# Strassen layers: T1 in place, T3 from T2, products reordered, weight bits first in the load queue, weight sums S2 and S4 on VectorE

**Profile.** How to read it: one execution, slowest core, us unless ns; L and a number is a source line. 1 busy time by engine, 2 the same in 40 slices (tenths; PEclk the granted TensorE clock), 3 DMA queues, 4 the chain that set the end, 5 groups by cost and what they waited for, 6 DMA issues and landing times.

```text
span 1655.6 us, 21306 instructions; the slowest of 8 cores (1643.8 to 1655.6 us)
## 1 busy us (share of the span) xinstructions
PE 1529.0 (92%) x7170; PEld 689.2 (42%) x7184; DVE 1051.8 (64%) x1500; ACT 418.1 (25%) x525; POOL 382.3 (23%) x134
## 2 busy tenths in 40 slices
PE   2999899999988999999997599999999999999688
PEld 1444344444433444444443144444344444444233
DVE  5118999999787554564555677336554555555776
ACT  2215777767401111111111001331111111111000
POOL 2000000000011332332333244000332332233363
PEclk8999999999999999999999799999999999999899
DMA  8905115121331111111115374230111111111433
GB/s 199 178 14 140 33 33 90 39 38 58 106 127 48 52 39 52 39 39 52 39 52 124 86 174 126 77 95 8 51 39 52 39 47 44 42 48 34 132 123 120
DMA packets 48969, 121.02 MB, mean 73 GB/s; under 512 B 5344, under 2 KB 21856, under 8 KB 48480
## 3 DMA queue, kind: packets, MB, share of 16 engines
q1 hardware_dynamic: 41664, 96.58, 20.3%
q0 software_dynamic: 4896, 14.69, 5.7%
q10 hardware_dynamic: 2304, 8.39, 1.6%
HBM read 115.45 MB, written 18.87 MB: 81 GB/s over the span
## 4 chain that ended last, share of the span: by engine, by line
PE 66%; DVE 14%; issue 8%; DMA 5%; POOL 2%; ACT 2%; SPq 1%; DVEq 0%; POOLq 0%; ACTq 0%
PE ps L468 50%; PE ps L349 8%; DVE mem L738 3%; PE ps L446 2%; DMA xr<-x_fm 2%; PE ps L367 2%; PE ps L375 2%; PE ps L410 1%; DVE l_T L877 1%; DMA wv<-w_v 1%; POOL w_P L998 1%; DVE bnd L735 1%; POOL w_P L992 1%; DMA raw<-k2t 1%; DMA k0r<-k0b 1%
## 5 line engine op out<-in xcount | busy, mean ns | idle before, releaser
L468 PE MATMUL ps<-h_sb,w_P 128*128 128x512 f16 x2560 | 577.6, 384 | 25.1 <-POOL w_P L998 19.0
L468 PE MATMUL ps<-l_T,w_P 128*128 128x512 f16 x1920 | 438.6, 381 | 37.8 <-DVE l_T L874 37.8
L468 PEld LDWEIGHTS ps<-h_sb,w_P 128*128 128x128 fp8e4 x2560 | 252.4, 99 | 337.0 <-issue 43.3
L992 POOL TENSOR_TENSOR w_P<-w_P,w_P 128x2048 fp8e4<-128x2048 fp8e4 x40 | 153.2, 3829 | 878.4 <-PE ps L468 517.1
L468 PEld LDWEIGHTS ps<-l_T,w_P 128*128 128x128 fp8e4 x1920 | 188.1, 98 | 276.2 <-issue 60.4
L998 POOL TENSOR_TENSOR w_P<-w_P,w_P 128x2048 fp8e4<-128x2048 fp8e4 x40 | 158.9, 3972 | 10.8 <-POOL w_P L992 10.8
L826 DVE TENSOR_TENSOR w_P<-raw,raw 128x512 int32<-128x512 int32 x40 | 27.6, 691 | 175.8 <-PE ps L468 171.2
L624 ACT ACTIVATE h_sb<-sum_u,tcols_sb 128x512 f16<-128x512 f32 x32 | 23.1, 722 | 453.9 <-DVE sum_u L937 453.9
L820 DVE TENSOR_SCALAR w_P<-raw 128x512 int32<-128x512 int32 x120 | 116.0, 994 | 22.4 <-DMA raw<-k2t 22.4
L349 PE MATMUL ps<-xn_sb,w 128*128 128x512 f16 x512 | 119.4, 390 | 10.9 <-ACT h_sb L474 7.2
L410 PE MATMUL ps<-xn_sb,kq_sb 128*128 128x512 f16 x512 | 115.7, 379 | 1.3 <-issue 1.3
(11 more groups left out here) (114 smaller groups left out, 1398.7 us busy)
## 6 DMA issues: line engine op xcount, KB each, us to landing
raw<-k1t SPq DMA_DIRECT2D x64, 512.0 KB, 3.6
xt<-x_tm SPq DMA_DIRECT2D x16, 512.0 KB, 10.7
k0r<-k0t SPq DMA_DIRECT2D x64, 128.0 KB, 2.2
k0r<-k0b SPq DMA_DIRECT2D x64, 128.0 KB, 3.3
acc_d<-ob SPq DMA_DIRECT2D x8, 1024.0 KB, 4.1
raw<-k2t SPq DMA_DIRECT2D x16, 512.0 KB, 5.1
accb<-acc_d SPq DMA_DIRECT2D x16, 512.0 KB, 7.8
xr<-x_fm SPq DMA_DIRECT2D x16, 512.0 KB, 9.2
```

The costliest lines, as they stand in the source:

```text
L468: mm = e.matmul(ps, lhsT=wp8[prod][:, kc, :], rhs=operand(layer, prod, kc), start=(kc == 0), stop=(kc == 15))
L992: e.tensor_tensor(wp8["P6"][:], wp8["P5"][:], wp8["P1"][:], op=ALU.subtract, saturate=False).then_inc(r_w8["P6"], 1)
```

**Old kernel.**

| what | value |
|---|---|
| time, median of 3 executions (lowest, highest) | 1657.03 us (1655.44, 1759.06) |
| the profiled execution's own time, and its span on the slowest core | 1657.25 us, 1655.6 us |
| spans of the eight cores | 1643.8 to 1655.6 us |
| TensorE busy with matmuls | 1529.0 us, 92% |
| VectorE busy | 1051.8 us, 64% |
| ScalarE busy | 418.1 us, 25% |
| GpSimd busy | 382.3 us, 23% |
| chain that ended last, by engine | TensorE 66%, VectorE 14%, issue 8%, DMA 5%, GpSimd 2%, ScalarE 2% |

**Task.**

```python
def _conn_dense(kernel_bool, x):
    w = jnp.where(kernel_bool, 1.0, -1.0)
    return x @ w
...
xn = _layernorm(x)                                  # 16384 x 1024
h = jnp.concatenate([xn, -xn], axis=-1)
h = relu(s0 * _conn_dense(k0, h)) * 2               # 2048 -> 4096
h = relu(s1 * _conn_dense(k1, h)) * 2               # 4096 -> 4096
h = s2 * _conn_dense(k2, h)                         # 4096 -> 1024
out = x + (xn + attention(xn)) + h
```

**Change tried.** TensorE's order becomes P1, P2, P3, P5, P6, P7, P4, and the banks of a pair begin six further on. T1 is written over its block of the activations before the layer begins: between the units of the output projection, behind the weight preparation of "l0", or one block per pair of l1. T3 is made from T2 (T2 minus the first block) and no longer on its own. T2, T3 and T4 stay at the start of the layer. `code_sums` moves from GpSimd to VectorE, behind the sum of P3. In the load queue the bits of the next pair come ahead of the accumulators and of x, and those of the first pair ahead of the stores. In l2 the additions to the accumulator stand behind the sum of P4 for the first pair, and all but one of them for the others. For the first pair of a group GpSimd's `add_x` waits for the last T4. The sums' buffers change roles accordingly.

```diff
-PRODUCTS = ("P1", "P2", "P3", "P7", "P5", "P6", "P4")
+PRODUCTS = ("P1", "P2", "P3", "P5", "P6", "P7", "P4")
...
-            use((layer, gr, i, prod), (7 * j + k) % 8)
+            use((layer, gr, i, prod), (7 * j + k + 6) % 8)
...
+        def code_sums(j):
+            slot_free(j, "P6")
+            e.wait_ge(r_w8["P5"], j + 1)
+            e.wait_ge(r_w8["P2"], j + 1)
+            e.tensor_tensor(wp8["P6"][:], wp8["P5"][:], wp8["P1"][:], op=ALU.subtract,
+                            saturate=False).then_inc(r_w8["P6"], 1)
+            e.wait_ge(r_w8["P6"], j + 1)
+            slot_free(j, "P3")
+            e.tensor_tensor(wp8["P3"][:], wp8["P2"][:], wp8["P6"][:], op=ALU.subtract,
+                            saturate=False).then_inc(r_w8["P3"], 1)
...
+        def operand_1(layer, gr, k):
+            if layer == "l2":
+                e.wait_ge(r_h2, 64 * gr + 4 * k + 4)
+            else:
+                emptied(e, ("l0", gr, k))
+                emptied(e, ("l0", gr, 16 + k))
+            b11, t1, b21, b22 = blocks(layer, k)
+            e.tensor_tensor(t1, t1, b11, op=ALU.subtract).then_inc(r_T[1], 1)
...
+                if t == 2:
                     e.wait_ge(r_T[1], base + k + 1)
-                    e.tensor_tensor(t2, b22, t1, op=ALU.subtract).then_inc(r_T[2], 1)
+                    e.tensor_tensor(out, b22, t1, op=ALU.subtract).then_inc(r_T[2], 1)
                 else:
                     e.wait_ge(r_T[2], base + k + 1)
-                    e.tensor_tensor(t4, t2, b21, op=ALU.subtract).then_inc(r_T[4], 1)
+                    e.tensor_tensor(out, t2, b11 if t == 3 else b21, op=ALU.subtract).then_inc(r_T[t], 1)
...
-            if n == 27:
+            if n == 10:
                 code_a(0)
-            if n == 29:
+                code_s1(0)
+            if n == 12:
                 code_s3(0)
-                code_s1(0)
                 code_minus_a22(0)
+            if n == 14:
+                code_sums(0)
+            if 14 <= n < 30:
+                operand_1("l1", 0, n - 14)
...
             if i == 0:
-                operands(layer, gr, 3)
-                operands(layer, gr, 1)
+                if layer == "l2":
+                    operand_1("l2", gr, 15)
+                operands(layer, gr, 2)
             emptied(e, key + ("P1",))
             plus(key + ("P2",), c11, su).then_inc(drained[U[key + ("P2",)][1]], 1)
-            if layer == "l2":
+            if more:
+                code_a(j + 1)
+            if i == 0:
+                operands(layer, gr, 3)
+            if more:
+                code_s1(j + 1)
+            if i == 0:
+                operands(layer, gr, 4)
+            if layer == "l1" and i:
+                operand_1("l2", gr, i - 1)
+            plus(key + ("P6",), su, su).then_inc(drained[U[key + ("P6",)][1]], 1)
+            emptied(e, key + ("P6",))
+            plus(key + ("P5",), sw, su).then_inc(r_v, 1)
+            emptied(e, key + ("P3",))
+            e.wait_ge(r_v, j + 1)
+            e.tensor_tensor(s3[:], s3[:], sw[:], op=ALU.add).then_inc(r_c12, 1)
+            if more:
+                code_sums(j + 1)
+            if layer == "l2" and i:
                 e.wait_ge(r_xres, n + 2)
                 emptied(e, key + ("P2",))
                 add_half(n, 0, c11)
...
+            plus(key + ("P7",), su, su).then_inc(drained[U[key + ("P7",)][1]], 1)
...
+            plus(key + ("P5",), sw, su).then_inc(drained[U[key + ("P5",)][1]], 1)
             if more:
                 code_s3(j + 1)
...
+            plus(key + ("P4",), su, su).then_inc(drained[U[key + ("P4",)][1]], 1)
             if layer == "l2":
+                e.wait_ge(r_xres, n + 2)
+                if i == 0:
+                    add_half(n, 0, c11)
+                add_half(n, 1, s3)
+                add_half(n + 1, 1, sw)
                 emptied(e, key + ("P4",))
-                add_half(n + 1, 0, sw)
+                add_half(n + 1, 0, su)
...
         for j, (layer, gr, i) in enumerate(PAIRS):
+            if j + 1 < len(PAIRS):
+                load_bits(j + 1, 0)
+                load_bits(j + 1, 1)
+            if layer == "l2":
+                if i == 0:
+                    full(e, ("l1", gr, 15, "P4"))
+                load_acc(gr, i, 0)
+                load_acc(gr, i, 1)
...
-            if j + 1 < len(PAIRS):
-                load_bits(j + 1, 0)
-                load_bits(j + 1, 1)
```

More of the change, by code:

```diff
@@ L614, in act_prog @@
                 e.wait_ge(r_acc, 32)
+            copy_out(key + ("P1",), su, 1.0 if layer == "l1" else tcol("fin"))
+            copy_out(key + ("P3",), s3, 1.0 if layer == "l1" else tcol("fin"))
+            if j == 0:
                 e.wait_ge(d_acc[0], 64)
@@ L617, in act_prog @@
                 e.wait_ge(d_xs, 16)
-            copy_out(key + ("P1",), su, 1.0 if layer == "l1" else tcol("fin"))
-            copy_out(key + ("P3",), s3, 1.0 if layer == "l1" else tcol("fin"))
             if layer == "l1":
@@ L623, in act_prog @@
                 e.wait_ge(r_c12, j + 1)
-                e.activation(h2[:, i, 512:1024], su[:], AF.Relu, scale=tcol("sgh")).then_inc(r_h2, 1)
+                e.activation(h2[:, i, 512:1024], s3[:], AF.Relu, scale=tcol("sgh")).then_inc(r_h2, 1)
                 emptied(e, key + ("P5",))
-                e.activation(h2[:, 16 + i, 512:1024], s3[:], AF.Relu, scale=tcol("sgh")).then_inc(r_h2, 1)
+                e.activation(h2[:, 16 + i, 512:1024], sw[:], AF.Relu, scale=tcol("sgh")).then_inc(r_h2, 1)
                 emptied(e, key + ("P4",))
-                e.activation(h2[:, 16 + i, 0:512], sw[:], AF.Relu, scale=tcol("sgh")).then_inc(r_h2, 1)
+                e.activation(h2[:, 16 + i, 0:512], su[:], AF.Relu, scale=tcol("sgh")).then_inc(r_h2, 1)
             else:
@@ L843, in code_s3, with code_s1 @@
         def code_s3(j):
+            code_two(j, "P7", a11, a21, 2, 0)
+        def code_s1(j):
             e.wait_ge(d_raw[1], 16 * (j + 1))
-            code_two(j, "P7", a11, a21, 0, 0)
-        def code_s1(j):
-            code_two(j, "P5", a21, a22, 2, SUM)
+            code_two(j, "P5", a21, a22, 0, SUM)
         def code_minus_a22(j):
             code_sign(j, "P4", a22, MP1)
-        def operands(layer, gr, part):
-            h = hid[layer]
-            base = 16 * (2 * gr + (layer == "l2"))
-            for k in range(16):
-                b11, t1, b21, b22 = h[:, k, 0:512], h[:, k, 512:1024], h[:, 16 + k, 0:512], h[:, 16 + k, 512:1024]
-                t2, t3, t4 = [T_sb[layer, t][:, k, :] for t in (2, 3, 4)]
-                if part == 3:
-                    if layer == "l2":
[L862 to L872, removed]
@@ new lines, in blocks @@
+        def blocks(layer, k):
+            h = hid[layer]
+            return h[:, k, 0:512], h[:, k, 512:1024], h[:, 16 + k, 0:512], h[:, 16 + k, 512:1024]
+        def operand_1(layer, gr, k):
[6 more added lines that the diff above has]
+            e.tensor_tensor(t1, t1, b11, op=ALU.subtract).then_inc(r_T[1], 1)
@@ new lines, in operands @@
+        def operands(layer, gr, t):
+            base = 16 * (2 * gr + (layer == "l2"))
+            if t == 2:
+                for p in PRODUCTS if PAIR_N[layer, gr, 0] else ():
+                    full(e, PAIRS[PAIR_N[layer, gr, 0] - 1] + (p,))
+                if layer == "l1":
+                    for m in range(28 if gr else 31, 32):
+                        emptied(e, ("l0", gr, m))
+            for k in range(16):
+                b11, t1, b21, b22 = blocks(layer, k)
+                out = T_sb[layer, t][:, k, :]
+                t2 = T_sb[layer, 2][:, k, :]
+                if t == 2:
@@ L909, in dve_prog @@
                     diff0(n)
+                    if n >= 53:
+                        operand_1("l1", 1, n - 53)
+                for k in range(11, 16):
+                    operand_1("l1", 1, k)
             key = (layer, gr, i)
@@ L921, in dve_prog @@
                 add_half(n, 0, c11)
[L922 to L927, removed]
+            plus(key + ("P7",), su, su).then_inc(drained[U[key + ("P7",)][1]], 1)
+            emptied(e, key + ("P7",))
+            e.wait_ge(r_c12, j + 1)
+            plus(key + ("P5",), sw, su).then_inc(drained[U[key + ("P5",)][1]], 1)
             if more:
                 code_s3(j + 1)
[L930 to L940, removed]
-            if layer == "l2":
[L942 to L946, removed]
+            emptied(e, key + ("P5",))
+            plus(key + ("P4",), su, su).then_inc(drained[U[key + ("P4",)][1]], 1)
+            if layer == "l2":
+                e.wait_ge(r_xres, n + 2)
[3 more added lines that the diff above has]
+                add_half(n + 1, 1, sw)
                 emptied(e, key + ("P4",))
-                add_half(n + 1, 0, sw)
+                add_half(n + 1, 0, su)
             if more:
@@ L982, in add_x @@
             e.tensor_tensor(accb[n % 4][:], accb[n % 4][:], xr[n % 2][:], op=ALU.add).then_inc(r_xres, 1)
[L984 to L1002, removed]
+        for layer, gr, i in PAIRS:
```

(24 more changed lines are left out.)

**Predicted.** TensorE was taken to set the time in the Strassen layers, with gains only where layers begin. 1657 - 75 (waits) + 14 (group 0's l1) + 1 (longer end) = 1597 us, between 1580 and 1620 us.

**Effect.** Faster: a run takes 1.4% less time than it did.

The changed kernel took 1632.18 and 1634.41 us, against 1655.36 to 1657.03 us of the kernel before: a ratio of 0.9863, with a 95% interval of 0.9835 to 0.9892. The profiled execution took 1632.18 us; its slowest core has a span of 1630.5 us, 25.1 us less than before.

A forecast was written before the change was run, and what follows sets the result against it.

The forecast's parts named there:

- the layer starts: Where layers begin, TensorE waits 61.6 us in all: 37.8 for T2, 19.0 for P3's weights, 4.8 for a PSUM bank.
- in l2 and in group 1 that nearly fits: VectorE's 16 blocks each of T2, T3, T4, 6.6 us a set, nearly keep ahead of products 3.45 us apart.
- the old wait for T2: At layer starts TensorE waits 37.8 us; T2 stands on VectorE behind an addition awaiting loaded data and late-loaded weight bits.
- a wait costs 1.2 times itself: At layer starts TensorE restarts slower after waiting, so about 75 us hang on 61.6 us of waits.
- The 14 us for group 0's l1: In group 0's l1 VectorE comes late from the projection, with T1 and the sums on top: 14 us lost.
- The longer end: Three further additions behind the last product lengthen the kernel's end by 1 us.
- The feared case: Byte-wise sums take some 7 us on VectorE, its chain 3 us late in 40 pairs: about 1,715 us; slower given 0.03.
- 2.8 us were expected: On VectorE, between P6 and the next P3, a weight sum takes about 2.8 us, the chain about 8.3 of 13.8 us.

**Why the prediction was wrong.**

The forecast was 1597 us, the kernel took 1632 to 1634 us. Its place for the gain, the layer starts, was right. One step failed, and what it left out is worth more than the whole error.

**Main cause.** In l2 the new load queue puts the next pair's weight bits ahead of the accumulator and x. The bits of a pair wait for VectorE to finish the previous weights, so the accumulators behind them are asked for one pair later: those of the second l2 pair 17 us after TensorE began that pair. They also took longer to land, a median of 15.6 us for x in place of 9.2 us. GpSimd adds x when they have landed, and VectorE, in order, waited 34.5 us in all for that (12.0 us before), in front of the sums that empty PSUM banks. At the end of group 0's l2 its last sum came 22.5 us behind TensorE's last product (7.4 us before), and the l0 that follows takes the banks of P7 and P4, the last two products: TensorE waited 23.4 us there, where it had waited 3.7 us. On the two cores where the loads landed sooner VectorE waited 7.1 us, and TensorE 13.1 and 13.6 us. With the loads issued one pair earlier the kernel took 1617.2 us, in one execution, and VectorE's wait for that addition vanished. With the addition moved behind the last sum of the pair, and the loads as late as ever, it took 1616.3 and 1617.1 us (1631.4 and 1633.0 us in two more, in which the median core was as fast). With only the queue's new order put into the kernel before, it took 1719 us, again in one execution, and VectorE waited 114.7 us for the additions. The first two of these runs account for 16 of the 36 us that the forecast missed.

**The step that failed: "in l2 and in group 1 that nearly fits".** It set VectorE's 16 blocks each of T2, T3 and T4, 6.6 us a set, against the products they precede, put the loss at nothing, and took the queue only as a gain. Yet the forecast had itself named an addition that waits for loaded data among the causes of the old wait for T2; it didn't ask when the new queue would load for that addition. For l1 of group 1 it was right: 386.8 us for 16 pairs, no loss at all. For l2 it was not: 107.5 and 111.9 us in place of the 96.7 us of four pairs without any wait, and 24.7 us more in the stretch behind group 0's l2. Together these are 10.8 + 15.2 + 24.7 = 50.7 us that the sum held at nothing. The miss is some 16 us smaller than that, because two other terms erred the other way (below).

**What the late loads don't explain.** VectorE makes P4's sum of the first l2 pair some 13 us after TensorE ended that product, with the T blocks and the sums ahead of it, and doesn't catch up; no run took the T blocks out. When the accumulators and x were asked for one pair earlier, 10 us of wait were left ahead of l0. Half of the loss in l2 itself is another matter: 12.9 us of waits for P3's weights, which VectorE sums. When the additions were last and most of the weight sums in l2 were left out too, these waits were gone, each l2 layer took 98.4 us, and the kernel 1605.8 and 1608.8 us. With the sums left out and the additions where the change has them it took 1623.3 and 1627.6 us (1640.0 us in a third execution), TensorE still waited 21.7 us ahead of l0, and VectorE's wait for GpSimd grew to 53.8 us: it waits for whichever is later, its own work or the data. The last 10 us down to 1597 us were not taken apart further. Two candidates were not tried. One is l0's weights, which the new queue also puts behind the next bits: with additions last and sums left out TensorE waited 14.1 us for them. The other is the bank shift: l0's first block used to take the banks of P7 and P5, and now waits for P4's sum, which ends 2.6 us after P5's in the changed kernel, so an estimated 2.6 us of the wait hang on it.

**The terms that held, and their sizes.** That a wait costs 1.2 times itself, 75 us for all, was a little low: by the starts of the stretches the kernel before lost 4.8 us ahead of l1 and 14.2 + 35.8 + 7.1 + 23.8 us over the wait-free times of the four layers, 85.7 us. The 14 us for group 0's l1 were too many: its 16 pairs took 4.3 us more than wait-free, and the first of them began at 482.3 us, 4.3 us later than if the projection's end, 478.0 us before, had stayed where it was: 8.6 us in all. The longer end was forecast at 1 us and was 1.1 us. With the measured sizes the sum is 1657 - 85.7 + 8.6 + 50.7 + 1.1 = 1632 us.

**The sums on VectorE.** The feared case, that a weight sum takes 7 us on VectorE and the kernel gets slower, did not come; 2.8 us were expected. The groups of VectorE after, and two groups of before that answer to the last two (partitions x elements, type, count, busy us, mean ns):

```profile
L859 DVE TENSOR_TENSOR w_P<-w_P,w_P 128x2048 fp8e4<-128x2048 fp8e4 x40 | 95.6, 2391 | 0.0
...
L821 DVE TENSOR_SCALAR w_P<-raw 128x512 int32<-128x512 int32 x120 | 49.2, 438 | 15.2 <-DMA raw<-k1t 14.1 <-issue 0.5 <-DMA raw<-k2t 0.5
L963 DVE TENSOR_TENSOR sum<-sum,sum_w 128x512 f32<-128x512 f32 x40 | 29.6, 740 | 4.5 <-DVE sum_w L923 0.5
```

```profile
L820 DVE TENSOR_SCALAR w_P<-raw 128x512 int32<-128x512 int32 x120 | 116.0, 994 | 22.4 <-DMA raw<-k2t 22.4
L937 DVE TENSOR_TENSOR sum_u<-sum_u,sum 128x512 f32<-128x512 f32 x40 | 91.7, 2293 | 4.2
```

A sum takes 2.4 us on VectorE (it took 3.8 to 4.0 us on GpSimd), 189 us in all. While GpSimd made them, VectorE's add of two SBUF tiles took 2293 ns and its sign codes 994 ns; now they take 740 and 438 ns. That alone gives back 62 + 67 = 129 us, and its additions to the accumulator, 61 us before and 22 us after, give back some 40 us more. This is why VectorE's busy time rose by 11.5 us only, from 1051.8 to 1063.3 us. With the sums back on GpSimd the changed kernel was at 0.9962 of the kernel before, in place of 0.9863, so their move belongs to what gained.

The Trainium skill, in "VectorE: DVE Perf Modes", section "The perf-mode tier table (the rule you actually need)", gives 2293 ns for a `tensor_tensor` of 2048 fp32 elements, its slowest mode; the sums of 2048 fp8 elements took 2290 ns where nothing disturbed them, so the trace shows bytes at that same pace.

**What to carry to other kernels.**

When a load is moved back in a queue, ask not only what now comes earlier but when the loads behind it are issued, what they wait for, and where in an in-order engine their first user stands: a late load costs by all the work behind that user. Either remedy gave some 16 us here, to ask earlier or to put the user behind the work that others wait for. Taking work off the engine that waits gave nothing at the place of the wait while the data came late.

**What was not expected of the hardware.**

In the first l2 pair of group 0 one sum on VectorE took 4.43 us, from 902.2 to 906.6 us, in place of 2.29 us, while GpSimd made its two additions of x, from 899.3 to 904.4 us:

```profile
899.34 5.10 POOL L1019 TENSOR_TENSOR accb<-accb,xr 128x1024 f32<-128x1024 f32 x2 [537.23 <-DVE l_T L898]
```

```profile
902.16 4.43 DVE L859 TENSOR_TENSOR w_P<-w_P,w_P 128x2048 fp8e4<-128x2048 fp8e4 x1
```

It ended 2.15 us after GpSimd, about its own length, as if it had not begun before. (The 2293 ns adds of the kernel before show the same: the one from 966.96 to 969.12 us ended 0.55 us after GpSimd's sum, at 968.57 us.) The Trainium skill, in "SBUF — State Buffer", section "SBUF: two separate sides", calls the port pair that the two engines share "an **exclusive lock**, not a bandwidth split"; these rows agree. The price here is that GpSimd's additions, released by the last T4, fall on VectorE's work: the add ahead of the sum took 1.81 us in place of 0.69 us and the sum 2.1 us more than undisturbed, 3.3 us together. TensorE stood 3.1 us for P3's weights, and the 32 matmuls behind ran for 8.75 us in place of 7.07 us, at a granted clock of 0.80 from 909.3 to 918.0 us, a mean of the two levels (1.2 and 2.4 GHz), after TensorE had stood idle.
